# Gate and up by three products per pair of octonion components

### What does this kernel compute?

```python
def ternary_dequant(W):
    scale = jnp.mean(jnp.abs(W))
    Wq = scale * jnp.clip(jnp.round(W / scale), -1.0, 1.0)
    return W + jax.lax.stop_gradient(Wq - W)
def oct_ternary_linear(xp, W):
    Wq = ternary_dequant(W)
    M = jnp.einsum('jik,jod->koid', S_OCT, Wq)
    return jnp.einsum('...id,koid->...ko', xp, M)
...
gate = oct_ternary_linear(xp, w_gate).reshape(B, T, -1)
up = oct_ternary_linear(xp, w_up).reshape(B, T, -1)
h = jax.nn.silu(gate) * up
out = oct_ternary_linear(hp, w_down).reshape(B, T, D)
```

### What does the change do?

The first 3 chunks of gate and up (the rest, hidden rows 128 to 169 of each component) stay as they were. The other 8 chunks are worked as 8 "trios" per half (4 pairs of output components times gate and up). A trio makes one shared product from sums of pairs of input components (`sums`, 4 matmuls) into one bank; ScalarE copies it to a second bank of PSUM; then 4 matmuls on pair tiles (`by_pair`) are accumulated on each of the two banks, which gives the two output components. That is 12 matmuls of 128x512 for two chunks that took 16. The pair tiles are made by 64 transfers a half from SBUF to SBUF, each of 16 partitions and 4 KB per partition, all issued on SP. The sums are made by GpSimd (`conv_sum`) and 16 small matmuls per pair of token tiles (`conv_sums`). The tables of the 8 chunks are made by 12 fills of 4 or 8 matmuls with 256 columns instead of `perm` products. Most of the `down` table is now made by GpSimd by sign multiplications. The second half's convolution moves from beside the first half's chunks to beside its `down` tiles. Three pairs of PSUM banks form a ring for the trios.

```diff
+def pair_terms(a, b):
+
+    p_, q_ = 2 * (a ^ b), 2 * (a ^ b) + 1
+    s00, s01, s10, s11 = (SIGN[2 * a + i, 2 * b + j] for i in range(2) for j in range(2))
+    assert s00 * s01 * s10 * s11 == -1
+    if s00 == s11:
+        return {p_: s00}, (1, {q_: s01, p_: -s00}), (0, {q_: s10, p_: -s00})
+    return {q_: s01}, (0, {p_: s00, q_: -s01}), (1, {p_: s11, q_: -s01})
+
+
+def tile_of(a, y, bp):
+
+    return tuple(pair_terms(a, 2 * bp + s)[1 + y][0] for s in range(2))
...
+            def by_pairs(half):
+
+                sp.wait_ge(y0hi_done, TPH * (half + 1))
+                sp.wait_ge(y0lo_done, TPH * (half + 1))
+                if half:
+                    sp.wait_ge(g_mm, HC)
+                    sp.wait_ge(u_mm, HC)
+                for apart in (1, 0):
+                    for bp in range(2):
+                        for e0 in range(2):
+                            e1 = e0 ^ apart
+                            for i, k in enumerate((NPAIR * bp + e0, NPAIR * bp + 2 + e1)):
+                                for r in range(R):
+                                    at = OB * (2 * r + i)
+                                    sp.dma_start(by_pair[at:at + OB, bp, e0, e1].bitcast(F32), plain[half][OB * k:OB * (k + 1), r].bitcast(F32)).then_inc(yt_in[apart], 16)
+
+            by_pairs(0)
+            for of in yt_in:
+                sp.wait_ge(of, 8 * R * 16)
+            sp.wait_ge(g_mm, RC)
+            sp.wait_ge(u_mm, RC)
...
+                if j == 2:
+                    by_pairs(1)
...
+            def conv_sum(i):
+
+                g = FIRST_TILES[i]
+                pool.wait_ge(convs_done, i + 1)
+                if i == TPH:
+                    pool.wait_ge(sums_mm, 2)
+                two = convs[i // TPH][:, i % 2].rearrange("p n (b e q) -> p n b e q", e=2, q=OB)
+                nc.gpsimd.tensor_tensor(csum[:, g % TPH].rearrange("p n (b q) -> p n b q", q=OB), two[:, :, :, 0], two[:, :, :, 1], ALU.add).then_inc(csum_done, 1)
...
+            def shared(half, u):
+
+                act.wait_ge(k_mm, TRIOS * half + u + 1)
+                nc.scalar.activation(RING[u % 3][1][:], RING[u % 3][0][:], ACT.Copy).then_inc(k_done, 1)
...
+                if f < MAIN_FILLS:
+                    of_both = [tern[:, 0:2].rearrange("p m (r w) -> p m r w", r=R)[:, :, r, 0:MAIN] for r in range(R)]
+                    a, kind = divmod(f, 3)
+                    if kind == 0:
+                        for t in range(2):
+                            for h in range(2):
+                                v = mm(to[64 * h:64 * h + 64, 2 * MAIN * t:2 * MAIN * (t + 1)].rearrange("p (m o) -> p m o", m=2), permk[:, a], of_both[2 * h + t],
+                                       start=True, stop=True)
+                    else:
+                        for bp in range(2):
+                            for r in range(R):
+                                v = mm(to[CH * r:CH * (r + 1), 2 * MAIN * bp:2 * MAIN * (bp + 1)].rearrange("p (m o) -> p m o", m=2), permy[:, a, kind - 1, bp], of_both[r],
+                                       start=True, stop=True)
                 else:
-                    pe.wait_ge(pg_done, OCT + k)
-                mm(in_bank(PG[0], CUT, HC), perm[:, k], chunks(CUT, HC)(tern[:, 0]), start=True, stop=True).then_inc(pg_mm, 1)
-
-            def up_rest(k):
-
-                if k == 0:
-                    pe.wait_ge(tern_rest, 2)
-                else:
-                    pe.wait_ge(pu_rest, k)
-                mm(in_bank(PG[1], CUT, HC), perm[:, k], chunks(CUT, HC)(tern[:, 1]), start=True, stop=True).then_inc(pu_mm, 1)
-
-            def down_table(k):
-
-                if k == 0:
-                    pe.wait_ge(attx_done, 1)
-                    pe.wait_ge(tern_rest, 3)
-                else:
-                    pe.wait_ge(pd_low, k)
-                    pe.wait_ge(pd_high, k)
-                for bank_, c0, c1 in ((PD[0], 0, CUT), (PD[1], CUT, HC)):
-                    v = mm(bank_[:, 0:(c1 - c0) * OUT8], perm[:, k], tern[:, 2, c0 * OUT8:c1 * OUT8], start=True, stop=True)
-                v.then_inc(pd_mm, 1)
+                    w = RC * OUT8
+                    for kk in range(2):
+                        v = mm(to[:, w * kk:w * (kk + 1)], perm[:, 2 * (f - MAIN_FILLS) + kk], tern[:, 2, DOWN_MAIN:], start=True, stop=True)
+                v.then_inc(fill_mm, 1)
...
+            def conv_sums(pair):
+
+                pe.wait_ge(csum_done, TPH if pair < 2 else TPH + 2 * (pair - 1))
+                if pair >= 2:
+                    pe.wait_ge(y0lo_done, 2 * pair + 2)
+                for t in range(2):
+                    for n in range(NPT):
+                        for h in range(2):
+                            at = 2 * P * t + 2 * CH * n
+                            v = mm(SUM[pair][64 * h:64 * h + 64, at:at + 2 * CH].rearrange("p (g o) -> p g o", g=4), csum[:, (2 * pair + t) % TPH, n],
+                                   ident.rearrange("p (g r) -> p g r", g=4)[:, :, 2 * CH // 4 * h:2 * CH // 4 * (h + 1)], start=True, stop=True)
+                v.then_inc(sums_mm, 1)
...
+            def shared(half, u):
+
+                n = HC * half
+                if u < 3:
+                    pe.wait_ge((silu_done, h_done, attx_done)[u], (n + RC, n + RC, 1)[u])
+                    if u == 2:
+                        pe.wait_ge(thr_done, 3)
+                    if u == 2 and half == 1:
+                        pe.wait_ge(y_done, TPH)
+                        pe.wait_ge(yt_done, TPH)
+                else:
+                    pe.wait_ge((silu_done, h_done)[(u - 3) % 2], n + trio_chunks(u - 3))
+                if u == 0:
+                    pe.wait_ge(sums_lo, 2 * (half + 1))
+                if half == 0:
+                    a = u // 2
+                    pe.wait_ge((even_done, odd_done)[3 * a % 2], 3 * a // 2 + 1)
+                to = RING[u % 3]
+                if u == 2 and half == 0:
+                    mm(to[1][:], tk[:, 0, 0, 0], sums[:, 0, 0], start=True, stop=True)
+                for t in range(2):
+                    for part in range(2):
+                        v = mm(to[0][:], tk[:, u // 2, t, u % 2], sums[:, t, part], start=(t == 0 and part == 0), stop=(t == 1 and part == 1))
+                v.then_inc(k_mm, 1)
+
+            def corrections(half, u):
+
+                a, m = divmod(u, 2)
+                pe.wait_ge(k_done, TRIOS * half + u + 1)
+                for y_ in range(2):
+                    if half == 0:
+                        f = 3 * a + 1 + y_
+                        pe.wait_ge((even_done, odd_done)[f % 2], f // 2 + 1)
+                    for bp in range(2):
+                        e = tile_of(a, y_, bp)
+                        pe.wait_ge(yt_in[e[0] ^ e[1]], 8 * R * 16 * (half + 1))
+                        for part in range(2):
+                            v = mm(RING[u % 3][y_][:], ty[:, a, y_, bp, m], by_pair[:, bp, e[0], e[1], part], start=False, stop=(bp == 1 and part == 1), skip_group_check=True)
+                    v.then_inc((g_mm, u_mm)[m], 1)
+
+            def by_trios(half, amid, after):
+
+                shared(half, 0)
+                for u in range(TRIOS):
+                    if u < TRIOS - 1:
+                        shared(half, u + 1)
+                    for step, of in amid.get(u, ()):
+                        step(of)
+                    corrections(half, u)
+                    for step, of in after.get(u, ()):
+                        step(of)
...
+            LATE = {0: ((7, late_conv, 0),), 1: ((0, across_conv, 4), (2, across_conv, 5), (3, across_conv, 6), (5, across_conv, 7)),
+                    2: ((0, conv_sums, 2), (3, conv_sums, 3))}
...
             first_chunks()
-            for half in range(2):
-                for c in range(0 if half else 2, HC):
-                    if half == 1 and c == 1:
-                        pe.wait_ge(amat_done, TPH - 1)
-                    hidden(half * HC + c, half)
-                    if half == 0 and c == 6:
-                        pe.wait_ge(pd_low, OCT)
-                        pe.wait_ge(pd_high, OCT)
-                        pe.wait_ge(xp_in[1], 16)
-                        conv(1, range(3))
-                    if half == 0 and c in (7, 8):
-                        across_conv(2 * c - 10)
-                        across_conv(2 * c - 9)
-                    if half == 1 and c in beside_hidden:
-                        for step, tile in beside_hidden[c]:
-                            step(tile)
-                pe.wait_ge(y0lo_done, NT)
-                for t in range(TPH):
-                    down(half * TPH + t)
+            rest_hidden(2, 0, (2, 3))
+            by_trios(0, {u: ((table, 6 + 2 * u),) for u in range(5)}, {u: ((table, 7 + 2 * u),) for u in range(5)})
+            pe.wait_ge(md_done, 2 * OCT)
+            pe.wait_ge(even_done, FILLS_OF_TABLES // 2)
+            pe.wait_ge(odd_done, FILLS_OF_TABLES // 2)
+            for j in range(TPH):
+                down(j)
```

(255 more changed lines are left out.)

483 lines of the change are left out of this document (215 added, 268 removed).

### Where does the old version spend its time?

How to read it: one execution, slowest core, us unless ns; L and a number is a source line. 1 busy time by engine, 2 the same in 40 slices (tenths; PEclk the granted TensorE clock), 3 DMA queues, 4 the chain that set the end, 5 groups by cost and what they waited for, 6 DMA issues and landing times.

```text
span 288.6 us, 4483 instructions
## 1 busy us (share of the span) xinstructions
PE 272.6 (94%) x1598; PEld 165.4 (57%) x1598; DVE 140.3 (49%) x402; ACT 77.1 (27%) x138; POOL 70.0 (24%) x69
## 2 busy tenths in 40 slices
PE   7878999999999999999999999997599999999994
PEld 3345677688877778788877774332133333333482
DVE  3367765766713342577331355410457241063795
ACT  2465654344111123333311112210001011112300
POOL 0531600000000000007422224457423444222310
PEclk9999999999999999999999999999599999999999
DMA  7999700000000100048019999637989999994947
GB/s 264 392 365 329 253 10 0 3 0 2 0 36 36 39 3 34 2 139 299 1 21 401 400 421 420 256 100 215 376 281 398 413 421 393 422 407 149 403 178 266
DMA packets 19302, 61.68 MB, mean 214 GB/s; under 512 B 4411, under 2 KB 6107, under 8 KB 14928
## 3 DMA queue, kind: packets, MB, share of 16 engines
q1 hardware_dynamic: 14368, 51.03, 46.3%
q0 software_dynamic: 3472, 7.81, 7.7%
q10 hardware_dynamic: 1440, 2.56, 2.4%
HBM read 54.63 MB, written 13.47 MB: 236 GB/s over the span
## 4 chain that ended last, share of the span: by engine, by line
PE 79%; DVE 8%; DMA 5%; another core or an unknown queue 4%; ACT 2%; issue 1%; SPq 0%; ACTq 0%; DVEq 0%; POOLq 0%
PE bank L1369 27%; PE bank L1520 21%; PE bank L1556 14%; DVE acc L1227 4%; PE bank L1493 3%; PE bank L1424 3%; DMA xp_first<-in_xp 3%; PE bank L1252 2%; PE bank L1445 2%; DVE acc L1232 2%; DMA wbuf<-r_tab 1%; PE bank L1431 1%; DMA r_tab<-res,recs 1%; PE bank L1314 1%
## 5 line engine op out<-in xcount | busy, mean ns | idle before, releaser
L1520 PE MATMUL bank<-wbuf,xT 128*32 128x512 f32 (+1 forms) x432 | 75.8, 607 | 5.7 <-DVE xT L1045 5.7
L1556 PE MATMUL bank<-md,hid 128*128 128x512 f32 x176 | 48.2, 414 | 0.0
L636 POOL DMA_INDIRECT slots<-kept,sid x16 | 15.9, 995 | 122.4 <-DVE sid L1009 119.3
L1520 PEld LDWEIGHTS bank<-wbuf,xT 128*32 128x32 f32 (+1 forms) x432 | 20.2, 124 | 44.0 <-issue 37.1
L1045 DVE COPY xT<-bank 128x512 f32<-128x512 f32 x20 | 13.8, 691 | 52.9 <-PE bank L1493 38.0
L1556 PEld LDWEIGHTS bank<-md,hid 128*128 128x128 f32 x176 | 31.7, 189 | 8.3 <-issue 2.9
L1369 PE MATMUL bank<-y0hi,mg 128*128 128x512 f32 x88 | 35.2, 412 | 0.6 <-ACT y0hi L711 0.6
L1369 PE MATMUL bank<-y0hi,mu 128*128 128x512 f32 x88 | 33.7, 396 | 0.7 <-DVE mu L907 0.7
L829 ACT ACTIVATE res<-bank,recs 128x512 f32<-128x512 f32 x20 | 13.7, 687 | 76.7 <-PE bank L1520 60.3
L1369 PE MATMUL bank<-y0lo,mg 128*128 128x512 f32 x88 | 33.7, 394 | 0.2 <-DVE y0lo L903 0.2
L1369 PE MATMUL bank<-y0lo,mu 128*128 128x512 f32 x88 | 33.6, 393 | 0.0
(11 more groups left out here) (198 smaller groups left out, 302.3 us busy)
## 6 DMA issues: line engine op xcount, KB each, us to landing
wbuf<-in_w SPq DMA_DIRECT2D x32, 1024.0 KB, 8.4
r_tab<-in_zero SPq DMA_DIRECT2D x1, 4096.0 KB, 25.5
wbuf<-r_tab SPq DMA_DIRECT2D x8, 512.0 KB, 6.7
acc<-in_x SPq DMA_DIRECT2D x1, 2048.0 KB, 14.9
y_tab<-yv SPq DMA_DIRECT2D x8, 256.0 KB
out<-acc ACTq DMA_DIRECT2D x8, 256.0 KB, 2.2
base<-in_base SPq DMA_DIRECT2D x3, 352.0 KB, 7.5
xp_first<-in_xp SPq DMA_DIRECT2D x1, 1040.0 KB, 7.3
```

What stands on the lines that cost most here:

```text
L636: pool.indirect_dma_start(out=slots, out_offset=bass.IndirectOffsetOnAxis(ap=sid[:, j, k:k + 1], axis=0), in_=rec[:, j, k], in_offset=None ...
L1520: v = mm(RS[t % 2][p0:p0 + w], xT[x_slot(t)][:, c, p0:p0 + w], wbuf[buffer(r)][:, c], start=(c == 0), stop=(c == DC - 1))
L1556: v = mm(DN[j % 2][:], hid[:, t, part, c], md[:, c], start=(c == 0 and part == 0), stop=(c == HC - 1 and part == 1))
```

### How fast was the old version?

| | before |
|---|---|
| time, median of 3 (lowest to highest) | 285.78 us (285.21 to 285.89) |
| span of the profiled execution | 288.6 us |
| PE busy | 272.6 us (94%) |
| DVE busy | 140.3 us (49%) |
| ACT busy | 77.1 us (27%) |
| POOL busy | 70.0 us (24%) |
| share of the chain that ended last: gate and up products, L1369 | 27% |
| share of that chain: expert products, L1520 | 21% |
| share of that chain: down products, L1556 | 14% |

### What was expected?

TensorE was taken to bound the kernel where the change acts. Net TensorE work of -4 us, +3 of waits between trios and about +7 for pair tiles summed to +6 us, so 291.5 us, range 280 to 305.

### Did it help?

New time over old: 1.062, so slower.

| | before | after |
|---|---|---|
| time, median (lowest to highest), 4 runs each | 285.68 us (285.21 to 285.89) | 303.25 us (302.3 to 304.49) |
| ratio, after to before | | 1.062 (95% interval 1.0589 to 1.065) |
| the profiled execution of after: its own time, its span | | 302.3 us, 300.3 us |
| PE busy in the profile | 272.6 us (94%) | 267.8 us (89%) |
| first down product of the first half | 74.3 us | 77.3 us |

A forecast was written before the change was run, and what follows sets the result against it.

The forecast's parts named there:

- TensorE bounds the stretch: Middle of the first half: TensorE busy for all of 16.00 us, so the change is worth its removed time less waits.
- The scheme saves 4 us of TensorE work net: Both halves: 14.7 us of products go, table fills add 3.7 us and sums 7, so TensorE work falls 4 us.
- 3 us of waits between trios: Between trios of 2.8 us, both halves: ScalarE's copy of the shared product and the split cost 3 us of waits.
- The sums: Added TensorE work: 64 small f32 matmuls at 0.10 to 0.12 us each, +7 us.
- The fills with 256 columns: New tables: 80 matmuls of 256 columns and 24 of 192 take 11.4 us against 7.7 before, +3.7 us.
- 64 issues at 0.42 to 0.61 us each, from 25 us on: SP's queue, first half: 64 issues take 27 to 39 us from the split of the input, near 25 us.
- The first 32 transfers are about in time: First half: 17 us of other TensorE work before the first correction roughly covers the first 32 pair-tile transfers.
- the last 32 are needed 8 us later: First half: two trios and fills give 8 us more before the second pair of components; the last transfers are late.
- Waits for pair tiles: TensorE waits 5 to 12 us in the first half, up to 10 in the second; about 7 entered the sum.
- Behind the trios everything only shifts: Expert stage: it only shifts, with no term of its own in the sum.
- The faster side: Whole kernel: issues at 0.35 us or less, both tile sets in time, end at 282 us; faster by over 0.3%, chance 0.27.

### Why was the prediction wrong?

The main cause of the 17.6 us is the pace at which one engine issues small transfers: SP took 0.66 us for each of the 64 transfers of a half, 42 us in all, and TensorE's products that read the copied tiles waited 12.5 us for them, with 2.0 us of slow clock behind. With the same transfers issued from SP, ScalarE and GpSimd together the kernel took 286.5 us instead of 303.3. The second cause, 6.5 us alone, is the later point at which VectorE works out the token slots in the second half, which delayed a store that TensorE then waited for: with only that work moved forward the kernel took 296.8 us.

Step by step:

- **TensorE bounds the stretch, so saved products count.** Right. With both causes mended (the split transfers and the earlier slots in one kernel) it took 281.8 us against 285.55 before, and TensorE reached the expert stage 7.3 us earlier.
- **The scheme saves 4 us of TensorE work net (fewer products, less costlier table fills and added sums), and 3 us of waits between trios leave 1 us.** Too small. Read start to start, products of gate and up, table fills and sums took 91.1 us in the kernel before and 80.3 us with both causes mended: 10.8 us less. Waits ahead of the expert stage grew by 2.2 us and other rows by 1.3, which leaves the 7.3 us. The sums were priced at 7 us, 0.10 to 0.12 us a matmul, from transposes of 128 columns; theirs have 64, and they took 4.2 us, 0.065 each. The fills with 256 columns were priced by their columns, 0.115 us a matmul. In the trace two trios with two fills between them start 52.57 - 48.73 = 3.84 us apart, and without fills 2.72 us, so a fill of four or eight such matmuls adds 0.56 us on the mean: 12 fills about 6.7 us instead of 9. The Trainium skill, in TensorEngine Tiling (Array Packing), Performance Considerations, has a 4-fold column tiling for a stationary operand of 32 columns. The trace agrees in direction only: by its columns a fill of eight would add 0.92 us, and it adds about 0.6 of that, not a quarter. No wait stood between the trios of the second half without a late tile: 2.72 us is 12 x 0.227. In the first half there was one of 1.1 us ahead of the first trio, and with both causes mended one of 0.7 us for ScalarE's copy.
- **64 issues at 0.42 to 0.61 us each, from 25 us on.** Both off, and they cancelled: the pace was 0.66 and the start 21.7, so the last transfer of the first half left at 64.0 us, where the slow end of the forecast has it. The bounds came from a single transfer at the start of the kernel and from 14 in a row of another kind. The pace doesn't depend on the bytes: with half of them in each transfer it was 0.66 again.
- **The first 32 transfers are about in time, and the last 32 are needed 8 us later, by the second pair of components.** Wrong in both parts. The first set made TensorE wait 3.2 us. The program reads the second set only in the third pair of components, 14.8 us of TensorE's work after the first correction (44.67 to 59.5), and there the wait was 6.4 us.
- **Waits for pair tiles: 5 to 12 us in the first half, up to 10 in the second, about 7 taken for the sum.** The mechanism was right, and this term of the sum is the step that failed. The waits were 3.2 + 6.4 us in the first half and 2.9 in the second, 12.5 in all, each inside its bounds. The middles of these bounds add up to 13.5; the 7 stood near their fast ends, without a reason. It also left out what an idle TensorE pays afterwards: 2.0 us at a lower granted clock behind the wait of 6.4 us.
- **Behind the trios everything only shifts.** This failed too, and it is a cause of its own. The diff moves the slot work on VectorE from 5 chunks before the end of the second half to its last trios. The last record was written from 160.8 us on instead of 139.9, SP issued the expert loads late and the store behind them, and TensorE waited 5.1 us and then lost 1.8 us at the slow clock. Moving the slot work forward alone brought 303.3 to 296.8 us. The wait didn't come from the late transfers: with the transfers split it was still 4.9 us.

In sum, forecast: 1 us saved and 7 lost, +6. Measured to the first expert product: 12.5 + 5.1 of waits and 3.8 of slow clock lost, and so about 6 saved by the scheme, +15.2. The 2.4 us behind that point have no run of their own. That the time fell inside the range of 280 to 305 us is no merit of the sum: the saving was put too low by some 5 us, the pair tiles too low by 7.5, and the late store with its slow clock, 6.9 us, wasn't in it.

The faster side had a chance of 0.27 through issues of 0.35 us or less and an end at 282 us. SP alone never had such a pace for these transfers. With three engines they went out at 0.50 us each in the second half (64 in 32.29 us), and that was enough to take all waits on pair tiles away; the kernel then took 286.5 us. It needed the earlier slots as well to come to 281.8, so that the forecast's 282 us was met is in part luck.

The Trainium skill says in DMA: Bandwidth & Descriptors, Issuing engines are not separate DMA queues, that starting transfers from several engines saves only the time it takes to start them, usually small beside the transfer. The trace agrees for one transfer, 0.66 us to start and 2.4 us from issue to landing. But the landings overlap and the starts of one engine don't: 64 in a row took 42 us, and sharing them was worth 16.8 us.

### What carries over to other kernels?

Price a set of small transfers by number times issue pace on its engine, and read that pace from back-to-back transfers of the same kind; if no row has them, put the doubt on the slow side. Then list what else stands in that queue and in the queues of the engines whose work was reordered, and follow each to the product that needs it: a saved product is worth nothing while its data is being issued. A wait of several microseconds on TensorE can cost more than its length, since the clock may be low behind it: 2.0 us more behind one of 6.4 us here, and 1.8 us more behind one of 5.1.

### What did the runs show of the hardware that was not expected?

- Transfers of 16 partitions from SBUF to SBUF took SP 0.66 us each from issue to issue, with 4 KB or 2 KB per partition. GpSimd issued the same in 0.48 to 0.50 us.
- The issuing engines are not independent. With the transfers split, SP took 0.68 us each for its first 31, beside 12 issues of ScalarE. Its next 8, beside 12 issues of GpSimd (41.8 to 47.9 us), took 1.0 us each. In the second half its first 5, beside and just behind 24 issues of GpSimd (81.1 to 92.7 us), took 1.8 us each, and the other 35, with GpSimd done, 0.67 again. Why is open.
- Eight transfers of 128 partitions took SP 8.83 us, 1.1 us each, so the cost of an issue is not fixed, but per byte it was nearly five times lower.
- The same wait, the first for pair tiles, was 3.22 us after the change and 3.75 us in the kernel with the slots worked out earlier. Behind it the eight corrections took 2.09 us in the one and 3.06 us in the other. The granted clock of the 6 us from 44 to 50 us was 1.00 in the one (2.4 GHz) and 0.72 on the mean in the other. The third wait shows the same: 2.89 us and then 2.08 in the one, 3.47 us and then 3.30 in the other. So a wait hardly longer can cost the clock, and the runs don't show where the edge is.
